# A clipped gate spread over three engines and unrolled, and pairs of normalisations merged into one stage

**Profile.** How to read it: one execution, slowest core, us unless ns; L and a number is a source line. 1 busy time by engine, 2 the same in 40 slices (tenths; PEclk the granted TensorE clock), 3 DMA queues, 4 the chain that set the end, 5 groups by cost and what they waited for, 6 DMA issues and landing times. The chain is left out here.

```text
span 4450.7 us, 74963 instructions
## 1 busy us (share of the span) xinstructions
PE 3846.9 (86%) x30130; PEld 1348.8 (30%) x30130; DVE 3488.4 (78%) x3656; ACT 2697.5 (61%) x4903; POOL 434.9 (10%) x316
## 2 busy tenths in 40 slices
PE   5888886678888877799999999999699688888787
PEld 2222222222222332233333333333244222222333
DVE  6999993399999537698988988987411699999288
ACT  2999994149999822244444444445233299999455
POOL 1000000000000005000000000000011100000066
PEclk6999997779999988899999999999799699999898
DMA  2000000120000001000000000000020200000020
GB/s 64 2 5 5 2 5 4 34 45 2 5 5 5 4 36 25 1 6 6 11 6 6 11 6 6 11 6 11 13 84 23 52 2 5 5 2 5 27 62 28
DMA packets 54764, 71.24 MB, mean 16 GB/s; under 512 B 20608, under 2 KB 32528, under 8 KB 53776
## 3 DMA queue, kind: packets, MB, share of 16 engines
q1 hardware_dynamic: 53856, 65.40, 5.6%
q10 hardware_dynamic: 576, 1.18, 0.1%
HBM read 55.41 MB, written 8.00 MB: 14 GB/s over the span
## 5 line engine op out<-in xcount | busy, mean ns | idle before, releaser
L678 DVE TENSOR_REDUCE att_tile_max<-psum 128x2 f32<-128x1024 f32 x1536 | 1745.5, 1211 | 40.4 <-PE psum L526 40.2
L662 ACT ACTIVATE att_probs<-psum 128x512 f32<-128x512 f32 x3072 | 1630.8, 597 | 112.1 <-PE psum L538 75.9
L557 PE MATMUL psum<-att_probs,v_ext 128*32 128x256 f32 x12288 | 983.5, 392 | 29.2 <-ACT att_o_sb L647 29.2
L1169 ACT ACTIVATE att_probs<-psum,exp_scale 128x512 f32<-128x512 f32 x1024 | 620.4, 689 | 572.7 <-PE psum L1066 572.7
L526 PE MATMUL psum<-k_all,q_all 24*128 24x512 f16 x3072 | 626.5, 405 | 248.5 <-DVE att_tile_max L678 186.5
L1188 DVE TENSOR_REDUCE att_tile_max<-psum 128x2 f32<-128x1024 f32 x512 | 626.9, 1224 | 188.6 <-PE psum L1047 180.3
L538 PE MATMUL psum<-q_all,k_all 26*128 26x512 f16 x3072 | 675.5, 388 | 3.8
L1217 DVE TENSOR_TENSOR att_sums<-att_sums,att_probs 128x1024 f32<-128x1024 f32 x448 | 558.7, 1250 | 22.0 <-ACT att_probs L1169 22.0
L1083 PE MATMUL psum<-att_probs,att_v_all 128*64 128x512 f32 x2048 | 495.5, 605 | 0.0
L526 PEld LDWEIGHTS psum<-k_all,q_all 24*128 24x128 f16 x3072 | 145.6, 91 | 930.6 <-DVE att_tile_max L678 843.4
L557 PEld LDWEIGHTS psum<-att_probs,v_ext 128*32 128x32 f32 x12288 | 244.7, 108 | 380.9 <-issue 314.2
(11 more groups left out here) (334 smaller groups left out, 3064.9 us busy)
## 6 DMA issues: line engine op xcount, KB each, us to landing
moe_gate<-gates_dram SPq DMA_DIRECT2D x64, 256.0 KB, 3.2
att_inverse_all<-inv SPq DMA_DIRECT2D x64, 128.0 KB, 2.9
moe_w<-in_l_w SPq DMA_DIRECT2D x24, 256.0 KB, 6.0
k_all<-k SPq DMA_DIRECT2D x36, 96.0 KB
q_all<-q SPq DMA_DIRECT2D x36, 96.0 KB
k<-proj_parts SPq DMA_DIRECT2D x12, 256.0 KB, 2.1
q<-proj_parts SPq DMA_DIRECT2D x12, 256.0 KB, 2.3
att_inverse_all<-inv SPq DMA_DIRECT2D x36, 64.0 KB
```

The lines of the kernel that those rows point to most:

```text
L557: mm = nc.tensor.matmul(psum[32 * j:32 * j + 32, O_BANK, at], v_ext[:, kt, 4 * g + j, :], probs[:, 4 * (s % SLOTS) + j, at], start=kt == 0 ...
L662: nc.scalar.activation(probs[:, 4 * (s % SLOTS) + j, :], psum[:, bank(("score", s, j)), :], ACT.Exp, scale=float(8 ** -0.5) / HALF_SCALE * ...
L678: nc.vector.tensor_reduce(tile_max[:, (p // TT) % 2, j0:j0 + 2, i // CH, i % CH], psum[:, 2 * (n % 2):2 * (n % 2) + 2, :], AX.X, ALU.max). ...
L1169: nc.scalar.activation(probs[:, 4 * (s % SLOTS) + j, :], psum[:, bank(("score", s, j)), :], ACT.Exp, scale=exp_scale).then_inc(ring_taken, 1)
```

**Starting point.**

| | us |
|---|---|
| time, median of 3 runs (lowest to highest) | 4450.15 (4446.69 to 4452.76) |
| profiled execution: its own time | 4452.48 |
| profiled execution: span | 4450.7 |
| TensorE (PE) matmuls busy | 3846.9 (86%) |
| VectorE (DVE) busy | 3488.4 (78%) |
| ScalarE (ACT) busy | 2697.5 (61%) |
| GpSimd (POOL) busy | 434.9 (10%) |

**Reference program.**

```python
def _layernorm(x, axis=-1, eps=1e-05):
    m = jnp.mean(x, axis=axis, keepdims=True)
    v = jnp.var(x, axis=axis, keepdims=True)
    return (x - m) / jnp.sqrt(v + eps)

def _L3_ffn_ref(x, norm_scale, gate_w, gate_b, mlp1_w, mlp1_b, mlp2_w, mlp2_b):
    LIMIT, ALPHA, EPS = 7.0, 1.702, 1e-05
    def _swiglu(h):
        x_glu = jnp.minimum(h[..., ::2], LIMIT)
        x_lin = jnp.clip(h[..., 1::2], -LIMIT, LIMIT)
        return x_glu * jax.nn.sigmoid(ALPHA * x_glu) * (x_lin + 1.0)
    def _moe(t, ...):
        ...
        def body(acc, ew):
            w1, b1, w2, b2, we = ew
            h = _swiglu(t @ w1 + b1)
            y = h @ w2 + b2
            return (acc + we[:, None] * y, None)
    ms = jnp.mean(x * x, axis=-1, keepdims=True)
    t = (x * jax.lax.rsqrt(ms + EPS) * norm_scale).reshape(Bx * Sx, Dx)
    y = _moe(t, gate_w, gate_b, mlp1_w, mlp1_b, mlp2_w, mlp2_b)
    return x + y.reshape(Bx, Sx, Dx)

    x = x + _L3_ffn_ref(_layernorm(x, axis=-1), ...)    # blocks 0 and 2 in the same form
```

**Modification.** Two things are done. The two normalisations before the experts become one stage (`normalise_twice`): both scales are worked out from the one variance, the second by a square root with another factor and bias, so that the second round of means, centring, squares and variances is gone, and with it a barrier. All 16 products, each on half a chunk's columns, are taken from the same centred data, behind four reciprocals, in one stage; the shift moves from VectorE to ScalarE.

In the expert stage of block 3 ScalarE takes the sigmoid straight from the PSUM bank, and VectorE adds the bias and multiplies by the sigmoid from the same bank in one instruction. ScalarE copies the other half, with its bias plus one, and GpSimd clips it in SBUF. VectorE then caps the gate's value at the one that it has at 7, and multiplies both in one instruction (monotone near the limit, so that it equals clipping before). The four chunks are unrolled on all engines for this stage, and VectorE and GpSimd carry their lag of two experts over the chunks' borders.

```diff
+GLU_LIMIT = 7.0
+GLU_ALPHA = 1.702
+GLU_TOP = GLU_LIMIT / (1.0 + float(np.exp(-GLU_ALPHA * GLU_LIMIT)))
...
+def normalise_twice(nc, psum, name, src, first, second, mean_w, pick, eps, gain, shift):
+    H = CW // 2
+    with ExitStack() as ctx:
...
+        centred = sb("centred", [P, S])
+        squares = sb("squares", [P, S])
+        spread = sb("spread", [P, 2, CW])
+        scale = sb("scale", [P, 2, CW])
+        scaled = sb("scaled", [P, S])
+        eps_col = sb("eps_col", [P, 2])
+        affine = sb("affine", [P, 2])
...
+        VAR_BANK = CH
+        PICK_BANKS = (0, 1, 2, 3, 5, 6, 7)
+        n_affine = 1 + (shift is not None)
+        pieces = [(i, k, c) for k in range(2) for i in range(2) for c in range(CH)]
+        def part(t, c):
+            return t[:, c * CW:(c + 1) * CW]
+        def piece(t, k, c):
+            return t[:, c * CW + k * H:c * CW + (k + 1) * H]
+        block = ctx.enter_context(nc.Block())
+        @block.sync
+        def _(sp):
+            sp.dma_start(affine[:, 0:1], gain).then_inc(affine_in, 16)
+            if shift is not None:
+                sp.dma_start(affine[:, 1:2], shift).then_inc(affine_in, 16)
+        @block.tensor
+        def _(pe):
+            for c in range(CH):
+                nc.tensor.matmul(psum[:, c, :], mean_w[:, :], part(src, c), start=True,
+                                 stop=True).then_inc(mean_ready, 1)
+            for c in range(CH):
+                pe.wait_ge(squares_ready, c + 1)
+                nc.tensor.matmul(psum[32 * c:32 * c + 32, VAR_BANK, :], mean_w[:, 0:32], part(squares, c),
+                                 start=True, stop=True).then_inc(var_ready, 1)
+            pe.wait_ge(centred_ready, CH)
+            for n, (i, k, c) in enumerate(pieces):
+                pe.wait_ge(scale_ready, 2 * k + i + 1)
+                after(pe, taken, n - len(PICK_BANKS) + 1)
+                nc.tensor.matmul(psum[:, PICK_BANKS[n % len(PICK_BANKS)], 0:H], pick[:, c * P:(c + 1) * P],
+                                 scale[:, i, k * H:(k + 1) * H], start=True, stop=True).then_inc(picked, 1)
+        @block.scalar
+        def _(act):
+            for c in range(CH):
+                act.wait_ge(centred_ready, c + 1)
+                nc.scalar.activation(part(squares, c), part(centred, c), ACT.Square).then_inc(squares_ready, 1)
+            act.wait_ge(eps_set, 2)
+            act.wait_ge(var_ready, CH)
+            nc.scalar.activation(spread[:, 0, :], psum[:, VAR_BANK, :], ACT.Sqrt,
+                                 bias=eps_col[:, 0:1]).then_inc(spread_ready, 1)
+            nc.scalar.activation(spread[:, 1, :], psum[:, VAR_BANK, :], ACT.Sqrt, scale=1.0 + eps,
+                                 bias=eps_col[:, 1:2]).then_inc(spread_ready, 1)
+            if shift is not None:
+                act.wait_ge(affine_in, 16 * n_affine)
+                for k in range(2):
+                    for c in range(CH):
+                        act.wait_ge(taken, pieces.index((1, k, c)) + 1)
+                        nc.scalar.activation(piece(second, k, c), piece(scaled, k, c), ACT.Identity,
+                                             bias=affine[:, 1:2]).then_inc(second_ready, 1)
+        @block.vector
+        def _(dve):
+            nc.vector.memset(eps_col[:, 0:1], eps).then_inc(eps_set, 1)
+            nc.vector.memset(eps_col[:, 1:2], eps * eps).then_inc(eps_set, 1)
+            for c in range(CH):
+                dve.wait_ge(mean_ready, c + 1)
+                nc.vector.tensor_tensor(part(centred, c), part(src, c), psum[:, c, :],
+                                        ALU.subtract).then_inc(centred_ready, 1)
+            def invert(k, i):
+                dve.wait_ge(spread_ready, i + 1)
+                nc.vector.reciprocal(scale[:, i, k * H:(k + 1) * H],
+                                     spread[:, i, k * H:(k + 1) * H]).then_inc(scale_ready, 1)
+            def multiply(n):
+                i, k, c = pieces[n]
+                bank = PICK_BANKS[n % len(PICK_BANKS)]
+                dve.wait_ge(picked, n + 1)
+                if i == 0:
+                    nc.vector.tensor_tensor(piece(first, k, c), piece(centred, k, c), psum[:, bank, 0:H],
+                                            ALU.mult).then_inc(taken, 1)
+                else:
+                    out = second if shift is None else scaled
+                    nc.vector.scalar_tensor_tensor(piece(out, k, c), piece(centred, k, c), affine[:, 0:1],
+                                                   psum[:, bank, 0:H], ALU.mult, ALU.mult).then_inc(taken, 1)
+            invert(0, 0)
+            invert(0, 1)
+            dve.wait_ge(affine_in, 16 * n_affine)
+            dve.wait_ge(centred_ready, CH)
+            invert(1, 0)
+            for n in range(CH):
+                multiply(n)
+            invert(1, 1)
+            for n in range(CH, 4 * CH):
+                multiply(n)
...
         total = sb("total", [P, CW])
         extra = sb("extra", [P, CW])
-        glu = sb("glu", [P, 4, CW])
+        b_sig = sb("b_sig", [P, E * HB])
+        b_lin = sb("b_lin", [P, E * HB])
         sig = sb("sig", [P, 4, CW])
+        glu = sb("glu", [P, 4, CW])
         lin = sb("lin", [P, 4, CW])
-        prod = sb("prod", [P, 4, CW])
+        clipped = sb("clipped", [P, 4, CW])
         w_in = [sem(f"w_in{e}") for e in range(E)]
...
         gate_in = [sem(f"gate_in{e}") for e in range(E)]
...
         block = ctx.enter_context(nc.Block())
         order = [0, 1, 2, 3] if kind == "gelu" else [0, 2, 1, 3]
...
         def over_chunks(eng, body):
             body(0)
-            with eng.Fori(1, CH) as c:
-                body(c)
+            if kind == "swiglu":
+                for c in range(1, CH):
+                    body(c)
+            else:
+                with eng.Fori(1, CH) as c:
+                    body(c)
         @block.sync
...
                             after(pe, h_done, c * NH + (k - 3))
                         else:
-                            after(pe, raw_ready, c * NH + 2 * (k // 2 - 1))
+                            after(pe, lin_ready if i % 2 else glu_ready, c * NY + (k // 2 - 1))
                         nc.tensor.matmul(psum[:, k % 4, :], w1[:, e, j * P:(j + 1) * P],
                                          t[:, bass.ds(c * CW, CW)], start=True, stop=True).then_inc(h_ready, 1)
                         done = k + 1 if kind == "gelu" else k // 2 + 1
-                        if (kind == "gelu" or j >= 2) and (not isinstance(c, int) or done > OUT_LAG):
+                        if (kind == "gelu" or j >= 2) and (not isinstance(c, int) or c or done > OUT_LAG):
                             out(c, done - 1 - OUT_LAG)
             over_chunks(pe, chunk)
...
             act.wait_ge(b_in, 32)
-            def gate_half(c, k):
-                act.wait_ge(glu_ready, c * NY + (k + 1))
-                after(act, h_done, c * NY + (k - 3))
-                nc.scalar.activation(sig[:, k % 4, :], glu[:, k % 4, :], ACT.Sigmoid,
-                                     scale=1.702).then_inc(sig_ready, 1)
+            if kind == "swiglu":
+                act.wait_ge(b_ready, 2)
             def chunk(c):
...
                             k = e * 2 + j
                             n = c * NY + k
-                            after(act, prod_ready, c * NY + (k - 3))
-                            for i, dst in ((0, glu), (1, lin)):
-                                b = e * HB + 2 * i + j
-                                act.wait_ge(h_ready, c * NH + (2 * k + i + 1))
-                                nc.scalar.activation(dst[:, k % 4, :], psum[:, (2 * k + i) % 4, :], ACT.Identity,
-                                                     bias=b1[:, b:b + 1]).then_inc(raw_ready, 1)
-                            if k:
-                                gate_half(c, k - 1)
-                if kind == "swiglu":
-                    gate_half(c, NY - 1)
+                            b = e * HB + j
+                            act.wait_ge(h_ready, c * NH + (2 * k + 1))
+                            after(act, glu_ready, c * NY + (k - 3))
+                            nc.scalar.activation(sig[:, k % 4, :], psum[:, 2 * k % 4, :], ACT.Sigmoid,
+                                                 bias=b_sig[:, b:b + 1], scale=GLU_ALPHA).then_inc(sig_ready, 1)
+                            act.wait_ge(h_ready, c * NH + (2 * k + 2))
+                            after(act, clipped_ready, c * NY + (k - 3))
+                            nc.scalar.activation(lin[:, k % 4, :], psum[:, (2 * k + 1) % 4, :], ACT.Identity,
+                                                 bias=b_lin[:, b + 2:b + 3]).then_inc(lin_ready, 1)
             over_chunks(act, chunk)
...
         def _(dve):
             dve.wait_ge(b_in, 32)
+            if kind == "swiglu":
+                nc.vector.tensor_scalar(b_sig[:, :], b1[:, :], GLU_ALPHA, None, ALU.mult).then_inc(b_ready, 1)
```

(179 more changed lines are left out.)

**Estimate beforehand.** The prediction took block 3's expert stage as one TensorE should bound but stalls at chunk borders. Saving 43 us there and 25 in the normalisations, together 68, gave 4382 us, range 4366 to 4402.

**Outcome.** The kernel now needs 1.7% less time.

| | before | after |
|---|---|---|
| time, median (us) | 4451.25 (4446.69 to 4452.76, 4 runs) | 4372.13 (4370.09 to 4376.28, 4 runs) |
| span of the profiled execution (us) | 4450.7 | 4370.8 |
| PE / DVE / ACT / POOL busy (us) | 3846.9 / 3488.4 / 2697.5 / 434.9 | 3814.5 / 3399.6 / 2662.2 / 404.6 |

The kernel after is faster: the ratio is 0.9831, with a 95% interval of 0.9819 to 0.9843, some 79 us. The spans of the two profiled executions lie 79.9 us apart, and the stages that were changed account for all of it. A pair of normalisations is taken here from the start of its first means to the first instruction of the routing behind it; the expert stage from its first matmul to the end of the last sum into `x`.

A forecast was written before the change was run, and what follows sets the result against it.

The forecast's parts named there:

- 68 us: Whole kernel: forecast saving, 43 us in block 3's expert stage plus 25 in the three pairs of normalisations.
- 25 us were forecast for the three pairs: Normalisations: merging each pair saves 9 us in block 2, about 10 in block 0, about 6 in block 3.
- the merged stage was put at 14 us: Block 2, from first reciprocal: four reciprocals (6.7 us), sixteen products (6.6) and a last shift, against 23.3 before.
- Blocks 0 and 3 were set by likeness: Normalisation pairs: about 10 us saved in block 0, about 6 in block 3, which has no second centring or shift.
- 183 us were forecast: Block 3's expert stage: 169 us of matmuls, 10 for lead-in and tail, 4 for waits; 226 become 183.
- The 392 matmul instructions at 0.43 us (169): Block 3's expert stage: TensorE's 392 instructions need 169 us at the unstalled pace of 0.43 us each.
- the slow lead-in and the tail: Block 3's expert stage: an estimated 10 us for its slow start and from the last gate to the sum.
- the 4 us of scattered waits: Block 3's expert stage: 4 us added to the matmul time for scattered waits.
- the drain at the borders: Block 3's expert stage: TensorE idles 5.19 us at a chunk's border behind GpSimd's product; the change removes this drain.
- "shortened": Block 3's expert stage: the change shortens the chain; no separate size was given.
- two copies a step: Block 3's expert stage: the change leaves ScalarE two copies a step, VectorE two products and half a take.
- The way to the other side: Expert stage: clip, sum and VectorE's products exclude one another; 3.9 us a step, 250 us, kernel about 4449; slower: chance 0.02.

**Why the prediction was right, and what it missed.**

In this part the gate is the chain of instructions on ScalarE, VectorE and GpSimd between an expert's first matmuls (W1) and its second (W2), a take is the VectorE instruction that weights an expert's finished output, and a border is the end of a chunk of 512 tokens. Carrying the lag means that VectorE and GpSimd finish a chunk's last experts while the next chunk has begun.

**The main cause.** The kernel went from 4451.25 to 4372.13 us because TensorE, which needs about 169 us for the matmuls of the expert stage, no longer waits there for the gate (226.0 to 177.3 us), and because the second round of each pair of normalisations is gone (31 us in the trace: 13.1, 10.8 and 7.3). In the expert stage most of the gain comes from the new chain, and little from the unrolling by itself. The stage's length in four kernels, all but the first with the merged normalisations:

| expert stage (us) | emptied at the borders | lag carried over them |
|---|---|---|
| old chain of the gate | 226.0 (kernel before) | 219.9 |
| new chain of the gate | 183.3 | 177.3 (kernel after) |

The new chain takes 43 us off in either column, and carrying the lag takes 6 off in either row. The new chain replaces several instructions at once, and no run takes one of them alone. The two kernels of the left column differ in one more thing: in the kernel before, with its loop, TensorE already begins the next chunk's W1 matmuls while the others finish; with the new chain TensorE was emptied as well.

**What held the old chain.** Inside a chunk it was VectorE, which was busy for 26.19 of 27.00 us in the kernel before, though its seven instructions of an expert need only some 3.7 us at their shortest. The busy times of that stretch, and lines from its timeline:

```profile
core 0: us, PE busy (x) PEld busy (x) DVE busy (x) ACT busy (x) POOL busy (x), PEclk, DMA share, GB/s
4240.00:4267.00 27.00, 23.40 (x53) 9.33 (x51) 26.19 (x31) 17.52 (x27) 16.70 (x14) 1.00 0.15 45
```

```profile
4245.04 1.39 POOL L1792 TENSOR_TENSOR moe_hidden<-moe_prod,moe_sig 128x512 f32<-128x512 f32 x1 [1.15 <-DVE moe_prod L1761]
4245.21 1.50 DVE L1756 TENSOR_SCALAR moe_lin<-moe_lin 128x512 f32<-128x512 f32 x1
4246.80 0.69 DVE L1761 SCALAR_TENSOR_TENSOR moe_prod<-moe_lin,moe_glu 128x512 f32<-128x512 f32 x1
4247.41 0.68 DVE L1739 TENSOR_TENSOR moe_gated<-psum,moe_gate 128x512 f32<-128x512 f32 x1
...
4248.79 1.46 POOL L1781 TENSOR_TENSOR moe_total<-moe_total,moe_gated 128x512 f32<-128x512 f32 x1
4249.04 1.49 DVE L1756 TENSOR_SCALAR moe_lin<-moe_lin 128x512 f32<-128x512 f32 x1
```

VectorE's clip of a tile in SBUF starts 0.17 us after GpSimd's product and lasts 1.50 us: it ends some 0.3 us after GpSimd's instruction. The next clip of this half meets GpSimd's running sum of the experts in the same way. The same instruction takes 0.41 us where GpSimd is quiet or begins after it. Twice an expert that is 2 us more, and where VectorE was the limit it stretched an expert from the 5.15 us that TensorE needs to 6.36. With GpSimd's product cut to a quarter of its columns, and VectorE's program as it was, the clip's median fell from 1489 to 426 ns and the kernel from 4450.28 to 4420.44 us. That run also shortened the product itself, so not all of the 30 us need be the clip's. In the new chain VectorE's five instructions of an expert (twice 0.75, three times 0.68) need some 3.5 us, hardly less than the 3.7, so what the change took off VectorE was mostly the time in which it was held up, and not work. The Trainium skill says in "SBUF — State Buffer", section "Who interferes with whom", that a VectorE instruction in a 2-port mode, which the form of this clip can enter, contends with GpSimd: the one that is issued first holds the shared ports for its whole length, and the other is fully blocked. The 411 against 1489 ns agree.

**What the borders cost.** With the shorter product, which freed the clip, the expert stage still took 198 us, some 20 more than in the kernel after. TensorE had no gap inside the chunks there; it stood idle for 4.0 to 4.3 us at each of the three borders (5.2 to 5.4 in the kernel before), and its next matmuls ran at a granted clock of 0.50 to 0.60. So the 6 us in the table are what carrying the lag is worth, and not what the borders cost with the old chain: the shorter chain took most of that cost away, and with the old chain carried over them VectorE became the limit instead.

**Direction and range: right.** 4382 us were forecast with 4366 to 4402, and 4372.13 came. The saving was forecast as 68 us and was 79; some 6 us of the difference lie in the normalisations and some 6 in the expert stage.

**The normalisations: right in mechanism, too small.** 25 us were forecast for the three pairs, 31.1 are in the trace, and with the merged pairs alone the kernel took 4419.9 us against 4450.28, with the expert stage at 225 us as against 226. In block 2 the merged stage was put at 14 us from the first reciprocal on and took 12.8, with a reciprocal at 1.66 and a product at 0.34 to 0.41 on average; 9 us were forecast as saved and 10.8 were. Blocks 0 and 3 were set by likeness, at 10 and 6, and gave 13.1 and 7.3.

**The expert stage: right in size, incomplete on what held it.** 183 us were forecast and 177.3 came. The 392 matmul instructions at 0.43 us (169) were the right base; the slow lead-in and the tail cost some 8.5 us together where 10 were added, and the 4 us of scattered waits did not come (TensorE waited 0.28 us behind its start). The step that failed is the account of what the change removes. It began with the drain at the borders, that is, with VectorE and GpSimd finishing a chunk before the next, and named the chain only as "shortened". Taking the drain away is worth 6 of the 49 us by itself: with the new chain emptied at every border the kernel took 4377.28 us, a border costs 1.48 us of waiting and the clock stays at 1.00 behind it, and with the old chain unrolled and its lag carried the kernel still took 4413.68 us. The limit inside a chunk, VectorE held up by GpSimd, was in the trace (experts up to 6.36 us apart, and a wait of 0.6 to 1.0 us for the take in 13 of the 32) and was not read; the shorter product, which freed the clip, took the stage from 226 to 198 us. The prediction also gave ScalarE two copies a step, where the new chain has a sigmoid and one copy; the sum does not use this.

**The way to the other side did not come.** It was that GpSimd's and VectorE's instructions would exclude one another, for 3.9 us in a step of half an expert, which TensorE passes in 2.57 us. The lines of the two tiles in the kernel after (shortest, median and longest, in ns):

```profile
L1918 POOL TENSOR_SCALAR moe_clipped<-moe_lin x64: 612/915/1091, 4195.2 to 4358.8; 128x512 f32<-128x512 f32 x64
L1851 DVE SCALAR_TENSOR_TENSOR moe_hidden<-moe_glu,moe_clipped x64: 678/681/723, 4196.8 to 4359.7; 128x512 f32<-128x512 f32 x64
```

The sum priced GpSimd's clip at 1.75 us, the stretched product of two tiles; the clip has one, and takes 0.61 to 1.09. VectorE's multiplication by the sigmoid reads the bank, and at 0.74 to 0.75 us throughout it is not held up. Only its last product reads two tiles in SBUF, and there it is now GpSimd that is stretched, from 612 to 915 ns, with 72 us of idle time in the stage to take it from. The same section of the Trainium skill states that a VectorE instruction with two inputs in SBUF contends with a GpSimd instruction that reads SBUF and one with at most one such input, outside the 2-port modes, does not. Both halves agree with these durations.

**What to carry to other kernels.**

When an engine looks full, compare the shortest and the median time of its instructions: 411 against 1489 ns for one form was the sign here that it was being blocked. Running the same instructions unrolled over the borders left the median at 1491 ns. Give VectorE and GpSimd instructions that do not meet in SBUF (here by taking one operand from the PSUM bank), and look at the steady state as well as at the borders: shortening the product, which freed the clip, was worth 28 of the 49 us, carrying the lag by itself 6. A drain at a border cost the less here the shorter the chain behind it was: TensorE stood idle for 5.2 to 5.4 us with the old chain, 4.0 to 4.3 with the shorter product and 1.48 with the new chain, with the border kept each time.

**What was not expected of the hardware.**

GpSimd's clip, one tensor and two constants, took 0.61 us at its shortest, where its product of two tensors of the same 128x512 took 1.27 at its shortest. And TensorE's clock stayed at its upper level (granted 1.00, the 2.4 GHz level) over idle times of 1.48 us at a border, between stretches in which it was busy without a gap; in the kernel before, and with the narrow product, the W2 pair behind 4.0 to 5.4 us of idle time took 2.07 us instead of 1.02 at all but one of those six borders, at a granted clock of 0.50, which is the lower level (1.2 GHz). With the old chain unrolled, the one wait of 2.46 us in a chunk lies between the two: the granted clock was 1.00 in the stretch around the first (4258 to 4268 us) and 0.84 and 0.83 around the other two (4311 to 4322 and 4363 to 4373).
